# Contextual-position attention: four scans of 256 elements as one of 1024, and the layouts that go with it

**Trace summary.** How to read it: one execution, slowest core, us unless ns; L and a number is a source line. 1 busy time by engine, 2 the same in 40 slices (tenths; PEclk the granted TensorE clock), 3 DMA queues, 4 the chain that set the end, 5 groups by cost and what they waited for, 6 DMA issues and landing times. The chain is left out here.

```text
span 2720.2 us, 45282 instructions
## 1 busy us (share of the span) xinstructions
PE 2318.3 (85%) x17138; PEld 1592.6 (59%) x17138; DVE 2175.0 (80%) x3559; ACT 1853.6 (68%) x3220; POOL 380.5 (14%) x398
## 2 busy tenths in 40 slices
PE   5899999995488788778888888888878868799998
PEld 4677777773255455445555555555545545567676
DVE  4666666664799999999999999999999997246453
ACT  1455555542699799779999999999979967212121
POOL 0000000000322122112222212222212211000000
PEclk9999999997699999889999999999999989899999
DMA  4022222222512112111212122121211100622421
GB/s 151 5 67 70 71 70 71 70 65 73 89 31 49 34 31 54 30 29 31 54 31 54 31 43 43 29 54 32 54 29 31 31 5 8 178 55 56 111 56 44
DMA packets 282744, 144.28 MB, mean 53 GB/s; under 512 B 189569, under 2 KB 274690, under 8 KB 282114
## 3 DMA queue, kind: packets, MB, share of 16 engines
q1 hardware_dynamic: 282370, 139.76, 21.8%
HBM read 93.59 MB, written 46.14 MB: 51 GB/s over the span
## 5 line engine op out<-in xcount | busy, mean ns | idle before, releaser
L1642 PE MATMUL banks_at<-at_k,at_q 128*128 128x512 bf16 (+2 forms) x1536 | 281.5, 316 | 95.6 <-DVE at_minus_top L2181 85.6
L1884 ACT COPY at_routed<-at_routed 128x1024 f32<-128x1024 f32 x320 | 335.1, 1047 | 31.3 <-DVE at_routed L2008 27.0
L2008 DVE COPY_PREDICATED at_routed<-at_lifted,at_routed 128x1024 f32<-128x1024 int16 x256 | 338.2, 1321 | 1.7 <-ACT at_routed L1884 1.7
L2181 DVE CUSTOM_DVE_ANT_0 at_logits<-banks_at,at_cope 128x1024 f32<-128x1024 f32 x256 | 310.2, 1212 | 9.0 <-PE banks_at L1642 8.7
L1723 PE MATMUL banks_at<-at_slants,keep_ident 128*128 128x256 f32 x512 | 277.7, 632 | 43.7 <-DVE at_slants L2036 43.7
L1891 ACT ACTIVATE at_logits<-at_logits,at_minus_top 128x1024 f32<-128x1024 f32 x256 | 293.9, 1148 | 6.7 <-DVE at_minus_top L2181 1.7
L1734 PE MATMUL banks_at<-keep_ident,at_logits 128*128 128x128 f32 x2048 | 276.4, 278 | 8.2 <-ACT at_logits L1891 1.3
L1734 PEld LDWEIGHTS banks_at<-keep_ident,at_logits 128*128 128x128 f32 x2048 | 219.5, 141 | 82.6 <-ACT at_logits L1891 69.1
L1898 ACT COPY at_probs_t<-banks_at 128x1024 f32<-128x1024 f32 x256 | 256.4, 1002 | 8.6 <-PE banks_at L1734 8.0
L1871 ACT ACTIVATE at_lifted<-at_floors 128x128 int16<-128x128 int16 (+2 forms) x896 | 260.7, 374 | 0.0
L1642 PEld LDWEIGHTS banks_at<-at_k,at_q 128*128 128x128 bf16 x1536 | 123.0, 101 | 203.2 <-DVE at_minus_top L2181 103.3
(11 more groups left out here) (332 smaller groups left out, 4418.0 us busy)
## 6 DMA issues: line engine op xcount, KB each, us to landing
scratch_q<-l_q SPq DMA_DIRECT2D x16, 768.0 KB, 5.3
scratch_k<-l_k SPq DMA_DIRECT2D x16, 768.0 KB, 4.7
l_w<-in_L_ffn_w SPq DMA_DIRECT2D x16, 704.0 KB, 6.0
at_k<-scratch_k SPq DMA_DIRECT2D x24, 384.0 KB, 5.2
scratch_v<-l_probs_t SPq DMA_DIRECT2D x16, 512.0 KB, 6.0
scratch_o<-at_out SPq DMA_DIRECT2D x64, 128.0 KB, 2.0
l_o_in<-scratch_o SPq DMA_DIRECT2D x16, 512.0 KB, 9.2
at_k<-scratch_k SPq DMA_DIRECT2D x24, 256.0 KB, 6.0
```

Source lines behind the costliest of these rows:

```text
L1642: last = nc.tensor.matmul(out, q[slot][:, tile, query_part, :], keys(key_part), start=(step == 0), stop=(step == len(PRODUCTS) - 1))
L1884: nc.scalar.copy(out, lower).then_inc(sig["laid"], 1)
L2008: nc.vector.copy_predicated(out, mask_of(m, level), upper).then_inc(sig["picked"], 1)
L2181: nc.vector.tensor_tensor_reduce(logits[:, done % 2, :], bank[:, 2:4, :].rearrange("p n c -> p (n c)"), cope[:, t, :], -1.0, 3.0e38, ALU.a ...
```

**Old kernel.**

- time, median of 3: 2726.96 us (2726.5 to 2730.96)
- the profiled execution: its time, its span: 2721.96 us, 2720.2 us
- VectorE busy: 2175.0 us (80%), 3559 instructions
- ScalarE busy: 1853.6 us (68%)
- TensorE busy (matmul): 2318.3 us (85%)
- GpSimd busy: 380.5 us (14%)
- granted TensorE clock, mean: 0.962
- the scans of `encode`, L2043: 256 of them, 171.3 us busy, 732 ns each
- `pass_steps`, L2031, 1100 to 1900 us: 33 of them, 40.3 us busy, 1221 ns each

**Task.**

```python
def _cope(q, sim, pos_emb):
    G = jax.nn.sigmoid(sim)
    P = jnp.flip(jnp.cumsum(jnp.flip(G, axis=-1), axis=-1), axis=-1)
    P = jnp.minimum(P, T_MAX - 1)
    P_floor = jnp.floor(P)
    P_ceil_i = jnp.ceil(P).astype(jnp.int32)
    P_floor_i = P_floor.astype(jnp.int32)
    E = jnp.einsum('bnc,ct->bnt', q, pos_emb)
    E_ceil = jnp.take_along_axis(E, P_ceil_i, axis=-1)
    E_floor = jnp.take_along_axis(E, P_floor_i, axis=-1)
    w = P - P_floor
    return w * E_ceil + (1.0 - w) * E_floor

sim = jnp.einsum('bid,bjd->bij', q, k) * scale
sim = sim + _cope(q, sim, pos_emb)
attn = jax.nn.softmax(sim, axis=-1)
out = jnp.einsum('bij,bjd->bid', attn, v)
```

**Change tried.** The four scans of `encode` become one over `[tile, key]` of 1024 elements. Its multiplier is a bf16 row `kept`, zero at the first key of each tile and one elsewhere, so that the running value starts anew there; the value that it starts from is added to the first element of `passed` by GpSimd. `passed` is stored with the tile outermost, and the code that writes it uses a transposed view of it. `cope` is stored as blocks of 256 keys, so that the first block of the four tiles is contiguous.

```diff
-        ones, caps = spread(one[:], P, WB), spread(cap[:], P, WB)
+        kept = sb("kept", [P, UT * WB], BF16)
+        caps = spread(cap[:], P, WB)
...
-        passed = sb("passed", [P, WB, UT])
+        passed_rows = sb("passed", [P, UT, WB])
+        passed = passed_rows[:].rearrange("p t j -> p j t")
...
-        cope = sb("cope", [P, UT, S])
+        cope = sb("cope", [P, S // WB, UT, WB])
...
+            starts = kept[:].rearrange("p (t j) -> p t j", t=UT)
+            nc.gpsimd.memset(starts[:, :, 0:1], 0.0).then_inc(ready, 1)
+            nc.gpsimd.memset(starts[:, :, 1:WB], 1.0).then_inc(ready, 1)
...
-                nc.gpsimd.tensor_tensor(passed[:, 0, :], first_odd[:], slopes[:, m % 2, 0, :], ALU.mult).then_inc(
+                nc.gpsimd.tensor_tensor(first_odd[:], first_odd[:], slopes[:, m % 2, 0, :], ALU.mult).then_inc(
+                    sig["first_step"], 1)
+                pool.wait_ge(sig["first_step"], m + 1)
+                nc.gpsimd.tensor_tensor(passed[:, 0, :], first_odd[:], slopes[:, m % 2, KNOTS - 1, :], ALU.add).then_inc(
                     sig["first"], 1)
...
-                nc.gpsimd.memset(cope[:, :, WB:S], 0.0).then_inc(sig["filled"], 1)
+                nc.gpsimd.memset(cope[:, 1:S // WB], 0.0).then_inc(sig["filled"], 1)
...
-                for t in range(UT):
-                    nc.vector.tensor_tensor_scan(
-                        cope[:, t, 0:WB], ones, passed[:, :, t], slopes[:, m % 2, KNOTS - 1, t:t + 1],
-                        ALU.mult, ALU.add).then_inc(sig["coped"], 1)
+                nc.vector.tensor_tensor_scan(
+                    cope[:, 0].rearrange("p t j -> p (t j)"), kept[:], passed_rows[:].rearrange("p t j -> p (t j)"),
+                    0.0, ALU.mult, ALU.add).then_inc(sig["coped"], UT)
...
-                more(nc.vector.tensor_tensor(cope[:, :, first:first + width], base[:, :, every],
+                more(nc.vector.tensor_tensor(cope[:, first // WB, :, first % WB:first % WB + width], base[:, :, every],
                                              frac[:, every, :].rearrange("p j t -> p t j"), ALU.add))
...
-                    logits[:, done % 2, :], bank[:, 2:4, :].rearrange("p n c -> p (n c)"), cope[:, t, :],
+                    logits[:, done % 2, :].rearrange("p (n j) -> p n j", j=WB),
+                    bank[:, 2:4, :].rearrange("p n (c j) -> p (n c) j", j=WB), cope[:, :, t, :],
                     -1.0, 3.0e38, ALU.add, ALU.min, minus_top[:, n % 2, t:t + 1]).then_inc(sig["logits"], 1)
```

More of the change, by code:

```diff
@@ L1497, in build_attention @@
             nc, ctx, "at",
-            "dve odd first first_odd coped gate_sim tanhs gate tanhs_ahead gate_ahead scanned low counted flag floors16 lifted laid picked slants encoded filled "
+            "dve odd first first_odd first_step coped gate_sim tanhs gate tanhs_ahead gate_ahead scanned low counted flag floors16 lifted laid picked slants encoded filled "
             "table table_out sim logits exp inverted turned turned_out av av_out folded folded_out out "
@@ L1505, in build_attention @@
         units = [(n // per_head % SLOTS, n % per_head) for n in range(count)]
-        READY = 2 + LEVELS - 1
+        READY = 4 + LEVELS - 1
         turns = HEADS // SLOTS
@@ L2093, in head_more @@
                 more.tick(nc.vector.tensor_copy(last_slope[:], last_routed[:, behind - 1, :]))
-                more.tick(nc.vector.tensor_copy(last_base[:], cope[:, :, WB - 1] if blk == 1
+                more.tick(nc.vector.tensor_copy(last_base[:], cope[:, 0, :, WB - 1] if blk == 1
                                                 else base[:, :, behind - 1]))
```

**Outcome.** Slower: a run takes 2.2% more time than it did.

With the change the kernel takes 2787.24 us (median of 4 runs, 2782.64 to 2793.99) against 2728.96 us before (median of 4, 2726.5 to 2732.03): 58 us more, a ratio of 1.0215 with a 95% interval of 1.0188 to 1.0242. The profiled execution took 2790.36 us with a span of 2788.6 us; the mean granted TensorE clock was 0.959 (0.962 before).

The account below looks back on a forecast made before the run. The prediction took VectorE to bound attention: +48 us for the jumping write less 23 us for the merged scans gave +25, lowered to +23 us, so 2727 + 23 = 2750 us, 8 in 10 between 2736 and 2772 us.

Parts of the forecast that it names:

- VectorE's instructions come out in the span.: Attention: VectorE, busy 198.75 of 200 us, sets the pace, so work added or removed there shows in the span 64 times.
- The added cost of the multiplication: Steps' multiplication (128x1020): output jumping 1,024 bytes at every element costs about 0.75 us a unit, 48 us in all.
- the supporting pair on ScalarE: Copy of 256 elements with output stepping 16 bytes, 633 ns against 429 ns contiguous, taken to show writing is hit too.
- The 2 us taken off for caution: Sum lowered from +25 to +23 us, because the size of a write's jump on VectorE was borrowed from reads.
- Taking four scans as one: VectorE scans in each unit: 2.68 us for four becomes 2.32 us for one, saving 0.36 us, 23 us in all.
- Nothing else was to show: GpSimd's extra small operation and memset, the reduction's new operand view and rare further blocks should cost nothing that shows.
- The way to a faster kernel: Rival: jumping operands slow the scan; a single one takes 1.3 us, saving 88 us, ending near 2687 us; faster: 0.13.
- the first term: The jumping write of the steps' multiplication on VectorE, put at about 0.75 us a unit, 48 us in all.
- the second term: The merging of four VectorE scans into one, put at 0.36 us saved a unit, 23 us in all.

**Why the prediction was wrong in its size.**

The prediction said slower, 2750 us with a range of 2736 to 2772 us; the kernel took 2787 us. It had the direction and the main cause, and most of its error lies in one term.

The main cause of the outcome is the jumping write. The multiplication that writes the steps runs with the tile innermost, and since the change three of four of its 1020 output elements lie 1,024 bytes behind the one before (the fourth goes back to the next key of the first tile). It takes 2.02 us instead of 1.22 us. With this write and four scans, that is without the merging, the kernel took 2784.7 us, 56 us more than the 2728.8 us before; with a contiguous write and the single scan (a kernel for the time alone, as it adds up keys and tiles in the wrong order) it took 2729.7 us, the time of before.

Point by point:

- "VectorE's instructions come out in the span." True of the added work, false of the removed. VectorE's arithmetic was busy 99% of the time before, but its sequencer, the part that reads its instructions and runs loads and branches, was at its limit as well: from the start of the four scans to the next vector instruction there are 2.66 us on average, and the scans take up 2.6 of them. As long as it is covered this leaves no busy time and hardly any idle time; it can be read from the sequencer's records in the trace.
- The added cost of the multiplication was put at 0.75 us for each of the 64 units, from an addition that read at 16-byte steps. Measured: 0.80 us, 51 us in all. Right in kind, 3 us too small, and close by some luck: a read 16 bytes apart stood in for a write 1,024 bytes apart, and the supporting pair on ScalarE compared a copy with a tanh, not with a copy. The 2 us taken off for caution went the wrong way.
- Taking four scans as one was to save 0.36 us a unit, 23 us. The scan did shrink, from 2.68 to 2.28 us, but this is the step that failed: the time from its start to the next instruction stayed at 2.69 us, because VectorE's sequencer was still at the flag load, the branch and the semaphore increments that stand behind the scan; 2.77 us of this path (median) lie between the branch and the first increment. The idle time that the profile puts down to "issue" (no wait that it shows) rose from 3.4 to 30.0 us. So the saving of 23 us was 0: with the jumping write, four scans took 2784.7 us and one took 2787.2 us. Moving the flag's load ahead of the multiplication took 22 us off the changed kernel; with a contiguous write beside it (again with the sums in the wrong order) the kernel took 2711.9 us, 17 us under before. On the kernel before, with its four scans, the same move was worth 5 us, so about 12 of the 17 us are what the single scan pays once the load is out of the way.
- Nothing else was to show. TensorE gets the slants later by 0.8 us in each unit, and the reductions of the logits waited for TensorE 17.3 us instead of 8.7 us. With the jumping write alone it was 13.8 us. Some 5 to 9 us, which the sum left out. GpSimd's longer chain for the first element has no wait of VectorE behind it: it ends over 12 us before the multiplication does.
- The way to a faster kernel was a scan held back by its own jumping operands. Reading contiguous rows, a scan of 256 elements took 727 ns instead of 732 ns, and the one of 1024 took 2.28 us, not 1.3 us. So the rate, about 2 ns an element, does not come from this layout; that it comes from the recurrence is likely and not shown.

The sum as it should have been: 51 us for the write, nothing for the scans, 5 to 9 us of waits for TensorE, 56 to 60 us; measured 58 us.

The Trainium skill bears on the first term: its page "Vector Engine (DVE) Microarchitecture Reference", section "5.2 Measured stream behaviour on trn2", gives 1.71 ns a column for an output that hops 4 KiB at every element against 1.054 ns for contiguous streams. The trace agrees in kind: 1.98 ns an element (2017 ns / 1020) against 1.20 ns (1221 ns / 1020), 0.78 ns apart where the page has 0.66 ns. On the second term its page "Advanced Engine Details and Errata", section "Sequencer and Instruction Queues", says that other engine instructions can be read and queued while the sequencer works on a control instruction. Here slants and the scan, 3.4 us of work queued ahead of the branch, ran on while the sequencer was at it, which agrees; but from behind the branch the trace shows nothing sent until 2.77 us (median) had passed, and this shows up in the time once the queued work is too short.

What stays open: what fills the time between the branch and the first increment. It is 2.77 us in the median and over 2.5 us in 43 of 57 units of the changed kernel, and 0.5 us in 12. In the 45 others a transfer of 8,192 bytes of instructions starts before the first increment, which would fit a wait for the code at the branch's target; no run tested it. Only the load was moved; no run was made without the branch.

**What to carry to other kernels.**

When a layout is turned so that one instruction reads it contiguously, price the instruction that writes it: here 0.4 us won on the reader stood against 0.8 us lost on the writer. When vector instructions ahead of a branch or a register load are shortened, look at the time from the last of them to the next vector instruction beyond: control work of the sequencer shows in no busy time, and it becomes the limit once the work above it is too short. The records of the load, the branch and the first instruction behind it say how long it is. A load of a flag that is ready early can be moved up ahead of that work; here that took 0.35 us off the path, while the 2.8 us behind the branch stayed.

**What the runs showed of the hardware.**

A tensor-tensor operation on VectorE whose fp32 output steps by 1,024 bytes, with a step back at every fourth element, took 1.98 ns an element instead of 1.20 ns; the small form took 592 ns instead of 420 ns for 252 elements. For a scan of 256 elements the layout of one of the arrays it reads made next to no difference: 727 ns on contiguous elements, 732 ns on elements 16 bytes apart. Merging four scans of 256 into one of 1024 saved 0.40 us of execution, 0.13 us for each instruction left out. On VectorE's sequencer a register load took 0.34 us up to the branch, and from the branch to the first instruction behind it it was 2.77 us in the median and 0.5 us in 12 of 57 units. The path of load, branch and five increments kept the next vector instruction back until 2.69 us after the start of the scan on average, and 2.41 us with the load moved away.
